# Split weights held in SBUF, and the 640 scores of query tile 4 taken as 320 and 320

**Trace summary.** How to read it: one execution, slowest core, us unless ns; L and a number is a source line. 1 busy time by engine, 2 the same in 40 slices (tenths; PEclk the granted TensorE clock), 3 DMA queues, 4 the chain that set the end, 5 groups by cost and what they waited for, 6 DMA issues and landing times. The chain is left out here.

```text
span 2199.5 us, 41188 instructions
## 1 busy us (share of the span) xinstructions
PE 2036.7 (93%) x15377; PEld 1561.4 (71%) x15441; DVE 1570.0 (71%) x2761; ACT 1582.8 (72%) x3975; POOL 841.2 (38%) x623
## 2 busy tenths in 40 slices
PE   5699999999999999999999996599998889999978
PEld 3477777777777777777777772477776457777735
DVE  3666666666666666666666663599996569999947
ACT  2477767676776767677776765699998439999952
POOL 1533333333333333333333332455554115555520
PEclk9799999999999999999999997799999899999989
DMA  5000001100011000011100003011110001111101
GB/s 187 21 13 16 16 16 28 24 17 15 11 20 30 18 16 15 15 23 23 18 16 16 20 22 113 17 33 31 31 30 18 1 15 25 31 31 31 28 1 39
DMA packets 96794, 59.88 MB, mean 27 GB/s; under 512 B 71267, under 2 KB 79885, under 8 KB 96021
## 3 DMA queue, kind: packets, MB, share of 16 engines
q1 hardware_dynamic: 96596, 57.25, 10.9%
HBM read 34.16 MB, written 6.55 MB: 19 GB/s over the span
## 5 line engine op out<-in xcount | busy, mean ns | idle before, releaser
L723 ACT ACTIVATE p32A<-scA,nm 128x896 f32<-128x896 f32 (+3 forms) x257 | 245.3, 954 | 257.3 <-DVE nm L813 256.5
L875 POOL TENSOR_TENSOR qh<-qf,zero 128x512 fp32r<-128x512 f32 x130 | 135.1, 1039 | 583.7 <-DVE qf L785 583.7
L811 DVE TENSOR_TENSOR scA<-scA,nat 128x128 f32<-128x128 f32 x257 | 77.0, 300 | 302.6 <-PE scA L538 302.6
L813 DVE TENSOR_REDUCE nm<-scA 128x1 f32<-128x896 f32 (+3 forms) x257 | 263.3, 1025 | 8.8
L737 ACT ACTIVATE ptA<-turned 128x512 f32<-128x512 f32 (+3 forms) x512 | 245.0, 513 | 14.4 <-PE turned L575 14.0
L575 PE MATMUL turned<-ident,p32A 128*128 128x128 f32 x1664 | 247.8, 278 | 0.0
L1172 ACT ACTIVATE pb_l<-s_ps_l,nm_l,r_l 128x128 f32<-128x128 f32 x512 | 228.5, 468 | 13.2 <-DVE nm_l L1315 11.8
L883 POOL TENSOR_TENSOR ot<-oh,rb 64x1024 f32<-64x1024 f32 x65 | 154.7, 2380 | 215.6 <-DMA rb<-denominators 215.5
L575 PEld LDWEIGHTS turned<-ident,p32A 128*128 128x128 f32 x1664 | 186.5, 140 | 67.8 <-issue 65.3
L587 PE MATMUL po<-ptA,v 128*64 128x256 f32 (+1 forms) x1804 | 230.1, 365 | 0.0
L1360 POOL TENSOR_TENSOR pb_l<-pb_l,rs_l 128x512 f32<-128x512 f32 x128 | 160.3, 1252 | 128.8 <-DVE rs_l L1321 128.8
(11 more groups left out here) (202 smaller groups left out, 5441.8 us busy)
## 6 DMA issues: line engine op xcount, KB each, us to landing
rb<-denominators SPq DMA_DIRECT2D x64, 256.0 KB, 4.0
vs_l<-v_l SPq DMA_DIRECT2D x126, 128.0 KB, 2.3
split_weights<-whl SPq DMA_DIRECT2D x2, 2048.0 KB, 7.0
wts<-split_weights SPq DMA_DIRECT2D x10, 384.0 KB, 4.1
X<-in_xT_dram SPq DMA_DIRECT2D x1, 2048.0 KB
tab_of<-in_rot_dram SPq DMA_DIRECT2D x2, 1024.0 KB
out_dram<-X SPq DMA_DIRECT2D x8, 256.0 KB, 2.0
w<-in_qkv_dram SPq DMA_DIRECT2D x1, 1536.0 KB, 7.4
```

Of the source, the lines that this page charges most:

```text
L723: act.activation(p32[s][u % 2][:, 0:w], sc[s][:, 0:w], ACT.Exp, bias=nm[:, s, u % 2:u % 2 + 1], accum_out=den[:, e, t:t + 1]).then_inc(exp ...
L813: dve.tensor_reduce(nm[:, s, u % 2:u % 2 + 1], sc[s][:, 0:w], AX.X, ALU.max, negate=True).then_inc(mx_ready[s], 1)
```

**Old kernel.**

| | before |
|---|---|
| median of 3 runs | 2202.36 us (2201.33 to 2204.0) |
| the profiled execution's own time | 2201.29 us |
| its span | 2199.5 us |
| TensorE matmuls busy (PE) | 2036.7 us, 93% |
| VectorE busy (DVE) | 1570.0 us, 71% |
| ScalarE busy (ACT) | 1582.8 us, 72% |
| GpSimd busy (POOL) | 841.2 us, 38% |
| PE busy from 110 to 1195 us, inside the attention | 1085.0 of 1085.0 us |
| mean granted TensorE clock, share of full speed | 0.971 |

**Computes.**

```python
mod = (silu(c) @ wmod).reshape(B, 6, 1, -1)      # B = 4, S = 1024, D = 128
sa, ca, ga, sb, cb, gb = mod[:, 0], ..., mod[:, 5]
h = layernorm(x) * (1 + ca) + sa
x = x + ga * attention(h)      # 16 heads of 64, causal, relative positions
h = layernorm(x) * (1 + cb) + sb
x = x + gb * ffn(h)            # 2 layers: local attention (8 heads, window 64), layernorm, GELU-gated MLP

def attention(h):
    q, k, v = einsum('bsx,xAnh->Abnsh', h, w)
    q = q + q_bias
    a = einsum('bnqh,bnkh->bnqk', q, k) * 64 ** -0.5
    a = a + relative_causal(einsum('bnqh,nvh->bnqv', q, emb) * 64 ** -0.5)
    a = softmax(where(tril, a, -1e9))
    return einsum('bnqk,bnkh->bqnh', a, v).reshape(b, s, n * h) @ (out_kernel * scale) + out_bias
```

**Patch.**

- The split weights `whl` are kept in SBUF through the attention and read there by the projections; the scratch tensor in HBM, `wts` and `wv` are gone. For v, the moving operand is now two strips of 128 columns out of `whl`.
- In the first stage the inputs are loaded in another order, with a semaphore for each group, and the qkv weights last.
- The 640 columns of scores of query tile 4 are taken as 320 and 320, one half in each PSUM bank of `scA`, instead of 512 and 128; the maximum and the exponential read both halves in one instruction.
- At the end of the attention, projections and scores that no head uses are left out, and the last head's reciprocals are turned and spread by TensorE, and multiplied in by VectorE, instead of going through HBM and GpSimd.
- In the first normalisation the addition of the gated bias to X is done chunk by chunk in the loop rather than at its end. In the second, VectorE writes the odd chunks of Z (ScalarE wrote all), only layer 0's feed-forward weights are loaded and split, in the middle of the loop, and layer 1's are loaded and split during the MLP of layer 0.

```diff
-        whl = sb("whl", [P, PAIRS, 2, 4 * P], F32R)
+        whl = m.whl
...
-            sp.dma_start(w3[:, :, :], i["qkv"].rearrange("x a n h -> x a (n h)")).then_inc(loaded, 16)
-            sp.dma_start(wqT[:, :, :], i["wqT"]).then_inc(loaded, 16)
-            sp.dma_start(posT[:, :, :], i["posT"]).then_inc(loaded, 16)
-            sp.dma_start(biasT[0:DH, :], i["biasT"]).then_inc(loaded, 16)
-            sp.dma_start(cT[:, :], i["cT"]).then_inc(loaded, 16)
-            sp.dma_start(wmod[:, :], i["wmod"]).then_inc(loaded, 16)
+            sp.dma_start(wqT[:, :, :], i["wqT"]).then_inc(pos_in, 16)
+            sp.dma_start(posT[:, :, :], i["posT"]).then_inc(pos_in, 16)
+            sp.dma_start(cT[:, :], i["cT"]).then_inc(mod_in, 16)
+            sp.dma_start(biasT[0:DH, :], i["biasT"]).then_inc(mod_in, 16)
+            sp.dma_start(wmod[:, :], i["wmod"]).then_inc(mod_in, 16)
+            sp.dma_start(w3[:, :, :], i["qkv"].rearrange("x a n h -> x a (n h)")).then_inc(qkv_in, 16)
...
-            parts = scratch.rearrange("q p (a w) -> a p q w", a=2)
-            sp.wait_ge(wc_ready, 5)
-            sp.dma_start(parts[0], whl[:, :, 0, :].bitcast(F32)).then_inc(weights_out, 16)
-            sp.wait_ge(lo_ready, 1)
-            sp.dma_start(parts[1], whl[:, :, 1, :].bitcast(F32)).then_inc(weights_out, 16)
-            sp.wait_ge(weights_out, 32)
-
         @block.scalar
...
+                elif n % 2 == 1:
+                    b, c = n // 2, CH * (n % 2)
+                    dve.wait_ge(norm_ready, n + 1)
+                    for rows, o in ((slice(0, 64), 0), (slice(64, P), 1)):
+                        dve.tensor_scalar(m.Z3[rows, b, c + o:c + o + CH], dev[rows, n, :], scale(n)[rows], shift(n)[rows],
+                                          ALU.mult, ALU.add)
...
+                    if meanwhile:
+                        meanwhile["vector"](dve, n)
...
+        def first(dve):
...
-            for b in range(B):
-                x = m.X[:, S * b:S * b + S]
-                dve.tensor_scalar(x, x, a.gate_bias[:, b:b + 1], None, ALU.add)
-
-        return {"sync": sync, "between": between, "scalar": lambda act: None, "vector": vector, "gpsimd": gpsimd}
+
+        def vector(dve, n):
+
+            x = m.X[:, CH * n:CH * n + CH]
+            dve.tensor_scalar(x, x, a.gate_bias[:, n // 2:n // 2 + 1], None, ALU.add)
+
...
-        wts = [sb(f"wts{p}", [P, 2, 3, P], F32R) for p in range(2)]
-        wv = sb("wv", [P, 2, 2, P], F32R)
...
+        def wanted(it, h, u):
+
+            return it < ITERS - 1 or h == 0 or h < 3 and u < 2
+
+        def banked(it, h, u):
+
+            done = len(FIRST) + NP4 * (SLOT * it + h) + u
+            return done - 2 if it == ITERS - 1 and h >= 2 else done
...
+        def key_chunks(t):
+
+            w = P * (t + 1)
+            if t == 4:
+                return [(0, w // 2, 0), (w // 2, w, CH)]
+            return [(k0, min(k0 + CH, w), k0) for k0 in range(0, w, CH)]
+
+        def all_scores(s, t):
+
+            w = P * (t + 1)
+            if t == 4:
+                return sc[s][:, :].rearrange("p (a w) -> p a w", w=CH)[:, :, 0:w // 2]
+            return sc[s][:, 0:w]
...
-                        wh, wl = (wv[:, k, :, :].rearrange("p s w -> p (s w)") for k in range(2))
+                        out = bank[:, 2 * P * x:2 * P * x + 2 * P].rearrange("p (s w) -> p s w", s=2)
+                        wh, wl = (m.whl[:, pair:pair + 2, k, 3 * P:4 * P] for k in range(2))
                         pe.matmul(out, xh[:, tokens], wh, start=True, stop=False)
                         pe.matmul(out, xh[:, tokens], wl, start=False, stop=False)
                         mm = pe.matmul(out, xl[:, tokens], wh, start=False, stop=True)
...
-                    mm = three(bank[:, :], wts[p][:, 0, w, :], wts[p][:, 1, w, :], xh, xl)
+                    cols = slice(P * w, P * w + P)
+                    mm = three(bank[:, :], m.whl[:, pair, 0, cols], m.whl[:, pair, 1, cols], xh, xl)
...
-                for k0 in range(0, P * (t + 1), CH):
-                    k = slice(k0, min(k0 + CH, P * (t + 1)))
-                    mm = three(sc[s][:, k], qh[qs][:, rows], ql[qs][:, rows], kh[ks][:, k], kl[ks][:, k])
+                for k0, k1, at in key_chunks(t):
+                    k = slice(k0, k1)
+                    mm = three(sc[s][:, at:at + k1 - k0], qh[qs][:, rows], ql[qs][:, rows], kh[ks][:, k], kl[ks][:, k])
...
+                            if n == HEADS - 1 and u == NP4 - 1:
+                                return
...
-            pe.wait_ge(ot_ready, HEADS + 3)
+            pe.wait_ge(rcp_ready, HEADS)
+            pe.transpose(sc[1][0:TILES, 0:P], rcp[:, 1, :], m.ident[:, :]).then_inc(rcp_turned, 1)
+            pe.wait_ge(rcp_copied, 1)
+            for t in range(TILES):
+                mm = pe.matmul(sc[0][DH:P, P * t:P * t + P], m.sel[:, t, 0:DH].bitcast(F32), rcp_t[:, :], start=True, stop=True,
+                               skip_group_check=True)
+            mm.then_inc(rcp_spread, 1)
+            pe.wait_ge(ot_ready, HEADS + 2)
             pe.wait_ge(out_taken, 2 * HEADS + 2)
+            pe.wait_ge(last_ready, 1)
             product(po, 0, 1)
-            pe.wait_ge(v_ready, 4 * ITERS + 4)
+            pe.wait_ge(qf_ready, 2 * HEADS)
+            pe.wait_ge(last_ready, 2)
...
+                dst = p32[s][u % 2][:, 0:w]
+                if t == 4:
+                    dst = dst.rearrange("p (a w) -> p a w", a=2)
+                act.activation(dst, all_scores(s, t), ACT.Exp, bias=nm[:, s, u % 2:u % 2 + 1],
...
+                t = PAIRED[u][s]
+                k0, k1, at = key_chunks(t)[-1]
+                diagonal = sc[s][:, at + k1 - k0 - P:at + k1 - k0]
                 dve.wait_ge(sc_ready[s], NP4 * n + u + 1)
-                dve.tensor_tensor(sc[s][:, w - P:w], sc[s][:, w - P:w], m.nat[:, :], ALU.add).then_inc(masked[s], 1)
+                dve.tensor_tensor(diagonal, diagonal, m.nat[:, :], ALU.add).then_inc(masked[s], 1)
                 dve.wait_ge(masked[s], NP4 * n + u + 1)
-                dve.tensor_reduce(nm[:, s, u % 2:u % 2 + 1], sc[s][:, 0:w], AX.X, ALU.max, negate=True).then_inc(mx_ready[s], 1)
+                dve.tensor_reduce(nm[:, s, u % 2:u % 2 + 1], all_scores(s, t), AX.XY if t == 4 else AX.X, ALU.max, negate=True).then_inc(mx_ready[s], 1)
 
...
+            dve.wait_ge(rcp_turned, 1)
+            dve.tensor_copy(rcp_t[:, :], sc[1][0:TILES, 0:P]).then_inc(rcp_copied, 1)
             add_out(2 * HEADS + 1, slice(1, 3), 1)
+            dve.wait_ge(rcp_spread, 1)
+            dve.wait_ge(out_taken, 2 * HEADS + 2)
+            for c in range(2):
+                x = slice(CH * c, CH * c + CH)
+                dve.tensor_tensor(ot[DH:P, x], oh[DH:P, x], sc[0][DH:P, x], ALU.mult).then_inc(last_ready, 1)
             add_product(po, HEADS, 0, B - 1)
             add_product(g0, HEADS + 1, 1, B - 1)
...
-            pool.wait_ge(ot_ready, HEADS + 2)
-            normalise(HEADS - 1, 1)
...
+        def between(act, k):
+            if k == 4:
+                act.wait_ge(loaded, 16 * LOADS)
+                act.activation(w.wh[:, :], w32[:, :], ACT.Copy).then_inc(split_high, 1)
+                act.activation(w.w1h[:, :], w132[:, :], ACT.Copy).then_inc(split_high, 1)
...
+            m.whl = att.enter_context(nc.sbuf_tensor("whl", [P, PAIRS, 2, 4 * P], F32R))
+            add_mod_and_weights(nc, m, i)
...
+                    add_mlp(nc, m, layer, out if layer == DEPTH - 1 else None,
+                            load_layer(m, i, layer + 1) if layer < DEPTH - 1 else None)
```

More of the change, by code:

```diff
@@ L44, with add_mod_and_weights @@
     pass
-def add_mod_and_weights(nc, m, i, scratch):
+def add_mod_and_weights(nc, m, i):
     with ExitStack() as ctx:
@@ L106, in _ @@
         def _(pe):
-            pe.wait_ge(loaded, 96)
+            pe.wait_ge(pos_in, 32)
             for h in range(H):
@@ L112, in _ @@
             mm.then_inc(comp_ready, 1)
+            pe.wait_ge(mod_in, 48)
             for h in range(H):
@@ L124, in _ @@
         def _(dve):
-            dve.wait_ge(loaded, 96)
+            dve.wait_ge(mod_in, 48)
+            dve.tensor_scalar(m.bias[0:DH, :], biasT[0:DH, :], 1.0 / QKV_C, None, ALU.mult)
+            dve.wait_ge(qkv_in, 16)
             src = w3[:, :, :].rearrange("p a (q n) -> p a q n", n=P)
@@ L248, in normalise @@
                     dve.tensor_scalar(dev[:, n, :], dev[:, n, :], scale(n), shift(n), ALU.mult, ALU.add).then_inc(mod_ready, 1)
+                elif n % 2 == 1:
[4 more added lines that the diff above has]
+                                          ALU.mult, ALU.add)
             if dst == "Z":
                 dve.memset(m.Z3[64:P, :, 0:1], 0.0)
+            if meanwhile:
+                meanwhile["first"](dve)
             for n in range(N + LAG):
@@ L262, in _ @@
                 low_of_dst(N - 1)
-            if meanwhile:
-                meanwhile["vector"](dve)
         @block.scalar
@@ L289, in finish @@
```

(99 more changed lines are left out.)

66 lines of the change are left out of this document (9 added, 57 removed).

**Estimate beforehand.** TensorE was taken to bound the attention, other things the time at both its ends. Savings of 6.4 + 9 + 6 + 8 + 5 + 16 - 1.5 = 48.9 us gave 2153 us, with 2140 to 2167 us at 8 in 10.

**Outcome.** The kernel now needs 2.2% less time.

| | before | after |
|---|---|---|
| median | 2202.7 us (2201.33 to 2204.0) | 2153.57 us (2151.39 to 2156.94) |
| the profiled execution's span | 2199.5 us | 2152.8 us |

The median before is now that of four runs. The ratio is 0.9778, with a 95% interval of 0.9761 to 0.9795: the kernel takes 49 us less, and its median lies at the predicted 2153 us.

The account below looks back on a forecast made before the run.

Parts of the forecast that it names:

- Scores: Attention, query tile 4: six passes of 320 columns take 0.94 us against 1.04 us, 6.4 us saved over 64 heads.
- Start: Before the first normalisation: loading the position product's inputs first and no weight writes to HBM take 9 us off.
- Reload and additions to X: Before the attention's first projection: the weights' reload and four additions to X ahead of it are worth 6 us.
- Attention's end: Spreading the last denominators by matmuls saves 8 us; dropping eight projections and one set of scores counts 5 us.
- Second normalisation: The 13 us behind Z, mostly weight splitting, and half of 6.60 us of activations go: 16 us in all.
- First MLP: Layer 1's weight split now sits there and ScalarE takes it: 1.5 us given back.
- The way to the other side: Two strips halve v projections' rate: some 128 at 0.7 us add 90 us, giving 2242 us; slower given 0.03.

**Why the prediction was right in its total and wrong in its largest term.**

**The time is shorter by 49 us because five idle or underused stretches went, none of them more than a third.** By the two traces: 11.0 us ahead of the first normalisation, 6.1 us up to the attention, 7.3 us in its heads, 14.4 us at its end, 9.6 us in the second normalisation, less 1.6 us behind it. Putting the parts back one at a time gave, in the traces, 6.2 us (order of the loads), about 8.5 us (weights through HBM), some 8 us (512 and 128 columns), 14 us (end of the attention) and 9.1 us (second normalisation): 46 us together, as much as the 46.7 us between the spans. So the parts add up and hardly hide each other. By medians the same five came to 58 us, each uncertain by about 6 us.

**Scores, the split of query tile 4 into equal halves: forecast 6.4 us, right in mechanism, too small per head.** The forecast priced 128 columns by their own three starts, 0.29 us, and the new passes in proportion to their columns. Passes of 320 columns cost 0.15 us each as forecast, and the tile 0.97 us instead of 1.07 us. But the three passes of 512 columns behind the short ones took 0.75 us before and 0.69 us now, and that was left out. In the trace a weight load of this kind lasts 188 ns (mean), longer than the 110 ns from one short pass to the next; perhaps a short pass leaves too little time to load ahead for its successor. That is read from the loads' durations, not shown by a run. Together it is 0.155 us per head; 60 heads could have given 9.3 us and gave 7.1 us, since single heads got up to 0.8 us longer. 1.3 us of the missing 2.2 us are TensorE's waits at the product that needs the denominators of the head before.

**Start: forecast 9 us, measured 11.0 us.** The 7.1 us matmul group for the positions started when all inputs had landed before, at 13.12 us, and starts with its own two inputs now, at 6.76 us. With only the order of loads put back, VectorE waited 5.25 us for that product again and the stage ended about 6.2 us later; with only the write to HBM put back it ended about 4.5 us later. The forecast had lumped both into one number, too small by 2 us.

**Reload and additions to X: forecast 6 us, measured 6.1 us.** With the write and reloads put back, the way from the first normalisation's start to the first projection took 44.1 us, 3.4 to 4.6 us longer than without them. In the kernel before it took 45.8 us; the 1.7 us more fit the additions at the loop's end, 2.74 us there, which no run put back alone.

**Attention's end: forecast 8 us for the last head's denominators and 5 us for the dropped work, measured 9.1 and 5.3 us.** With the old end put back, 17.7 us passed from the last reciprocals to the product that needs them, against 8.4 us, and that part was 10 us longer. What the forecast did not name is the clock: after the long wait the last two products ran at a granted clock of 0.50 (2.08 and 1.91 us), and without it at 1.00 (1.10 and 1.02 us), which alone is 1.9 us. The dropped projections and scores, 6 us and about 1.6 us of TensorE's time, saved only 4 to 5 us: TensorE then waited for ScalarE (0.2 to 1.0 us at a time), as forecast.

**Second normalisation: forecast 16 us, measured 9.6 us. This is the step that failed.** The forecast took off the 13 us that passed behind Z, and half of the last 6.60 us of activations, and let the loop itself be as long as before. In the kernel before, the loop's last chunk was normalised 29.8 us after the stage's start, and Z was ready after 32.6 us:

```profile
1365.67 10.21 POOL L957 TENSOR_TENSOR tab_of<-tab_of,scl 128x1024 f32<-128x1024 f32 x4 [24.58 <-DMA w_of<-in_w_dram]
1366.04 2.51 DVE L236 TENSOR_TENSOR ln_rstd_l<-ln_rstd,ln_rstd_h 2x512 fp32r<-2x512 f32 x1 [1.00 <-ACT ln_rstd L284]
...
1375.80 0.69 DVE L245 TENSOR_TENSOR ln_dev<-ln_dev,ln_rb 128x512 f32<-128x512 f32 x1 [0.17 <-PE ln_rb L224]
```

The 13 us did go: 12.2 of them. The two other steps failed. The loop got longer: the last chunk is now normalised after 33.9 us, 4.1 us later. GpSimd's 10.3 us of work fall on VectorE's new writes of Z: a pair takes 4.71 us beside GpSimd and 1.10 us alone. With GpSimd's work held back until the loop was over, the last chunk was normalised after 29.6 us, 4.3 us sooner and as early as in the kernel before, and the stage got 4.6 us longer in all. In that run ScalarE's weight split was still in the loop, so the split is not what made the loop longer; TensorE's lower clock (a mean granted clock of 0.50, the 1.2 GHz level, from 1324 to 1343.6 us, after it had idled 2.43 us for ScalarE's squares; 0.65 with GpSimd held back) may carry part of the 4.3 us, and no run separated it. And of the last activations 3.3 us could not go: only 2.7 us lay between the last chunk's normalisation and Z before, and 1.1 us lie there now, so 1.6 us went. These two come to 5.8 us; with the 0.8 us left of the 13 us they make up the 6.4 us missed, but for rounding. The section "Who interferes with whom" of the Trainium skill's page "SBUF — State Buffer" states that VectorE in a two-port mode and GpSimd exclude each other for a whole instruction, whichever came first, and that `tensor_scalar` can enter such a mode; the trace agrees, with 4.71 us against 1.10 us.

**First MLP, where layer 1's loads and splits went: forecast -1.5 us, measured -1.0 us**, and another 1.2 us went in the second layer, whose instructions did not change. Neither is told from the spread: with layer 1's part taken out again the MLP took 58.8 us, inside the 58.3 to 59.2 us of the traces that have it there, and the last stretch took from 404.6 to 408.1 us over all traces.

**The total fell on the forecast partly by luck:** the 6.4 us too many in the second normalisation stand against 2.0 us too few at the start, 0.9 us in the heads and 1.4 us at the attention's end; the rest cancels. That leaves the traces 2 us short of the forecast, and the medians, with 49.1 us, on it.

**The way to the other side did not happen, and was priced at twice its size.** The fear was that v's projections would run at half their rate when they stream two strips of 128 columns out of the large tile. They stream them at the pace of before, 0.12 us from start to start, and with the compact tiles put back the heads took 1165.6 us against 1165.0 us. There are about 128 groups of three such passes, each 0.36 us long and not 0.7 us, so half the rate would have added some 46 us and not 90 us.

**What to carry to other kernels.**

Price a pass by where the next one starts, also the next one of another kind: here three passes of 128 columns among long ones cost their neighbour 0.06 us too, and equal halves were better than a full and a tiny chunk. When side work moves into a loop, price it beside the engines that it meets there: GpSimd's work on SBUF stretched VectorE's float32 `tensor_scalar` over four times, and the loop's 4.3 us are a third of the 13 us that the move set out to save. Before you take time off a tail, look up when its last input is ready: the tail can't end sooner. An allocation that stays resident removed waits only at the stage's edges here, since the reloads in between were already hidden, so sum the edges, not the bytes. A wait that goes can give back more than its length, when TensorE's clock had fallen in it.

**What the runs showed of the hardware that was not expected.**

The same attention code took 1147.1 us for 60 heads on one chip and 1165.0 us on another, with a granted TensorE clock of 1.00 in both. The write of the denominators and the wait for it took 11.8 us (median) instead of 10.9 us, the way on to GpSimd's product 4.6 us instead of 4.0 us, and TensorE waited 16.3 us in the product that needs them instead of 1.3 us. Why these transfers take longer there is not shown. A trip through HBM whose slack is just used up cost about 1 us on one chip and 0.8% of the time on the next.

Which of VectorE's instructions GpSimd holds up can be read off the two normalisations of the changed kernel. Beside GpSimd's `tensor_tensor` work the pair of `tensor_scalar` of 64x512 took 4.71 us instead of 1.10 us, an addition to X of 128x512 took 2.52 us (at 43.43 us) instead of 0.47 us, and a `tensor_tensor` of 2x512 with both operands in SBUF 2.82 us (at 50.85 us) instead of 0.68 us. A `tensor_tensor` of 128x512 with one operand in PSUM took 0.67 to 0.69 us beside it, as everywhere else.
